# A graph network on one core: the first pass keeps the edge layer's output in HBM, and the message stage reads it back

## The edit

The first pass stores the ReLU output of each pair of halves (96 rows of 1024 values, 393,216 bytes) in a table in HBM. Its outputs go round eight tiles in place of four, and a tile is written again only after its store has landed. The message stage loads the edge columns of each half (96 rows of 512 values, 196,608 bytes) from that table into one of four buffers. Its own loads of edge attributes, the matmuls with `w_edge` and their ReLU are gone. Some tiles share memory now (`h`, `dst_i` and `g_far` lie in `ea` and `g_dst`), so the message stage begins only when the last store has landed. On SyncE, the node numbers of the windows are read in one call for each half instead of one by one. A renamed helper and its two further callers, which compute what they did before, are left out of the diff below.

```diff
@@ -71,6 +71,7 @@
     x1_tab = nc.dram_tensor("x1", [n_pad, C], F32, kind="Internal").ap()
     lo_tab = nc.dram_tensor("lo", [his * P, 1], I32, kind="Internal").ap()
     sq_tab = nc.dram_tensor("sq", [chunks, P], F32, kind="Internal").ap()
+    feat_tab = nc.dram_tensor("edge_rows", [groups, C, 2 * COLS], F32, kind="Internal").ap()
 
     with ExitStack() as ctx:
         def maker(c, prefix=""):
@@ -127,13 +128,12 @@
             part_i = sb1("part_i", [P, 1], I32)
             tile_i = sb1("tile_i", [P, his], I32)
             g_dst = sb1("g_dst", [P, 2, NEAR, C])
-            g_far = sb1("g_far", [P, HALF, C])
+            g_far = g_dst[:].rearrange("p s u c -> p (s u) c")
             g_cols = sb1("g_cols", [C, 2, COLS])
-            feat = sb1("feat", [C + 1, COLS])
+            feat = sb1("feat", [C + 1, SLOTS, COLS])
             ea = sb1("ea", [P, 2, COLS])
             xc = sb1("xc", [C + 1, 2, COLS])
-            h = sb1("h", [C, COLS])
-            h4 = [h[:], feat[0:C, :], g_cols[:, 0, :], g_cols[:, 1, :]]
+            h = ea[0:C, 0, :]
             st = sb1("st", [C, 2 * groups, 6])
             ones = sb1("ones", [P, P])
             x_win = sb1("x_win", [XP, 2, HALF, XW, C])
@@ -142,8 +142,10 @@
             ident_w1 = sb1("ident_w1", [C, 2 * C])
             shifts = sb1("shifts", [C, C + 2])
             firsts = dinv[:]
-            dst_i = sb1("dst_i", [XP, COLS], I32)
+            dst_i = ea[0:XP, 1, :].bitcast(I32)
             hot_x = sb1("hot_x", [P, XW, COLS])
+            h_pairs = [feat[0:C, 0:2], feat[0:C, 2:4], g_cols[:], hot_x[0:C]]
+            h_edge = [h_pairs[i // 2][:, i % 2, :] for i in range(2 * SLOTS)]
             node_w = sb1("node_w", [P, XW])
             far = sb1("far", [P, 1])
             far_i = sb1("far_i", [1, 1], I32)
@@ -178,7 +180,7 @@
             ea_in, ea_used, e_relu, e_stat = (pair(k, 2 * SLOTS) for k in ("ea_in", "ea_used", "e_relu", "e_stat"))
             turned = pair("turned"); d_sum = pair("d_sum")
             src_cols = pair("src_cols"); dst_cols = pair("dst_cols")
-            mea_in = pair("mea_in", SLOTS); e_layer = pair("e_layer"); feat_set = pair("feat_set")
+            h_out = pair("h_out", SLOTS); feat_in = pair("feat_in", SLOTS)
             xc_in = pair("xc_in"); n_layer = pair("n_layer"); n_relu = pair("n_relu"); n_stat = pair("n_stat")
             pre = pair("pre"); msg_set = pair("msg_set"); stored = sem("stored")
             x_win_in = pair("x_win_in"); dst_in = pair("dst_in"); hot_x_set = pair("hot_x_set")
@@ -187,7 +189,7 @@
             p_shift = sem("p_shift"); p_bad = sem("p_bad"); p_mean = sem("p_mean")
             p_var = sem("p_var"); passed = sem("passed"); sp_passed = sem("sp_passed"); p_rows = sem("p_rows")
 
-            ps_t, ps_d, ps_e, ps_n, ps_p, ps_s = bank[0], bank[1], bank[2:4], bank[4], bank[5:7], bank[7]
+            ps_t, ps_d, ps_n, ps_p, ps_s = bank[0], bank[1], bank[4], bank[5:7], bank[7]
             ps_pre = [bank[2], bank[3], bank[4], bank[5]]
             halves = 2 * groups
             first_loads = [(w_edge[32 * k:32 * k + 4, :], a["W_edge"]) for k in range(SLOTS)]
@@ -211,6 +213,10 @@
             def in_all(s):
 
                 return (halves - s + 2 * SLOTS - 1) // (2 * SLOTS)
+
+            def pairs_in_all(k):
+
+                return (groups - k + SLOTS - 1) // SLOTS
 
             def edge_sums(eng, step, more=0, looped=True):
 
@@ -295,7 +301,7 @@
                 def edge_stats(s, it):
                     dve.wait_ge(e_relu[s], it + 1)
                     V.bn_stats(st[:, bass.ds(it * (2 * SLOTS) + s, 1), :].rearrange("p a k -> p (a k)"),
-                               h4[s % SLOTS]).then_inc(e_stat[s], 1)
+                               h_edge[s]).then_inc(e_stat[s], 1)
                     if peeled(it) and it == 0 and s == 2 * SLOTS - 1:
                         dve.wait_ge(p_far, 1)
                         step(V.tensor_scalar(far[:], ps_s[:, 0:1], 1.0, None, ALU.min))
@@ -311,7 +317,7 @@
                 for s in range(2 * SLOTS):
                     dve.wait_ge(e_stat[s], in_all(s))
 
-                step(V.bn_stats(st[:, halves - 1, :], h4[(halves - 1) % SLOTS][:, 0:last_cols]), "e_stats")
+                step(V.bn_stats(st[:, halves - 1, :], h_edge[(halves - 1) % (2 * SLOTS)][:, 0:last_cols]), "e_stats")
                 step(V.bn_aggr(mv[:, 0, :], st[:].rearrange("p a k -> p (a k)")))
                 step(V.tensor_scalar(sc[:, 0, 0:1], mv[:, 0, 1:2], EPS, None, ALU.add))
                 step(V.reciprocal(sc[:, 0, 0:1], sc[:, 0, 0:1]), "e_var")
@@ -374,6 +380,9 @@
                 def hots(b, i):
 
                     q = i % 2
+                    if peeled(b) and b == 0 and i == 0:
+                        for k in range(SLOTS):
+                            dve.wait_ge(h_out[k], 16 * pairs_in_all(k))
                     if later(b) or i:
                         dve.wait_ge(d_sum[1 - q], nth_of(b, i - 1) if i else b * (IN_BLOCK // 2))
                     dve.wait_ge(dst_in[q], nth_of(b, i) * 16)
@@ -386,7 +395,7 @@
 
                 def node_stats(b, i):
                     dve.wait_ge(n_relu[i % 2], nth_of(b, i))
-                    V.bn_stats(st[:, bass.ds(b * IN_BLOCK + i, 1), :].rearrange("p a k -> p (a k)"), h[:]).then_inc(n_stat[i % 2], 1)
+                    V.bn_stats(st[:, bass.ds(b * IN_BLOCK + i, 1), :].rearrange("p a k -> p (a k)"), h).then_inc(n_stat[i % 2], 1)
 
                 def columns(b, i):
                     dve.wait_ge(d_sum[i % 2], nth_of(b, i))
@@ -517,27 +526,38 @@
                     if peeled(it) and it == 0 and s == 2 * SLOTS - 1:
                         for to, of in loads:
                             sp.dma_start(to, of).then_inc(nodes_in, 16)
+                    if s % 2 == 1 and later(it):
+                        edge_layer_out(s // 2, it - 1)
+
+                def edge_layer_out(k, it):
+                    for s in (2 * k, 2 * k + 1):
+                        sp.wait_ge(e_relu[s], it + 1)
+                    pair_at = it * SLOTS + k
+                    if not peeled(it):
+                        pair_at = sp.snap(pair_at)
+                    sp.dma_start(feat_tab[bass.ds(pair_at, 1), :, :].rearrange("o c e -> (o c) e"),
+                                 h_pairs[k].rearrange("c k e -> c (k e)")).then_inc(h_out[k], 16)
+
                 prepass(sp, edge_stats)
+                for pair_at in range(groups - SLOTS, groups):
+                    edge_layer_out(pair_at % SLOTS, pair_at // SLOTS)
                 sp.wait_ge(edges_in, 16 * len(end_loads))
-
-                def edge_features(half):
-
-                    s, it = half
-                    ats = [it * (SLOTS * COLS) + (s + k) * COLS for k in range(2)]
+                for s in range(2 * SLOTS):
+                    sp.wait_ge(ea_used[s], in_all(s))
+
+                def features(s, it):
+                    pair_at = it * (SLOTS // 2) + s // 2
                     if not peeled(it):
-                        ats = [sp.snap(at) for at in ats]
-                    for k, at in enumerate(ats):
-                        if not there((s + k, it)):
-                            continue
-                        if peeled(it) and it == 0:
-                            sp.wait_ge(ea_used[s + k], in_all(s + k))
-                            sp.wait_ge(ea_used[s + k + SLOTS], in_all(s + k + SLOTS))
-                        else:
-                            sp.wait_ge(e_layer[k], nth((s + k, it - 1)))
-                            if not peeled(it):
-                                sp.sem_inc(sp_passed, 1)
-                        sp.dma_start(ea[32 * (s + k):32 * (s + k) + 5, 0, :], a["eaT"][:, bass.ds(at, COLS)]).then_inc(mea_in[s + k], 16)
-                edge_features((0, 0))
+                        pair_at = sp.snap(pair_at)
+                    if peeled(it) and it == 0 and s == 0:
+                        for k in range(SLOTS):
+                            sp.wait_ge(h_out[k], 16 * pairs_in_all(k))
+                        sp.wait_ge(steps, when["e_stats"])
+                    if later(it):
+                        sp.wait_ge(pre[s % 2], nth((s, it - 1)))
+                        if not peeled(it):
+                            sp.sem_inc(sp_passed, 1)
+                    sp.dma_start(feat[0:C, s, :], feat_tab[bass.ds(pair_at, 1), :, s % 2 * COLS:(s % 2 + 1) * COLS].rearrange("o c e -> (o c) e")).then_inc(feat_in[s], 16)
 
                 def messages(s, it):
                     here, last_one, two = (s, it), ago(s, it, 1), ago(s, it, 2)
@@ -547,13 +567,11 @@
                     more = at + skip
                     if not peeled(it):
                         at, more = sp.snap(at), sp.snap(more)
-                    lows = [sp.value_load(ends_i[0:1, 1, bass.ds(it * (SLOTS * HALF) + s * HALF + u, 1)], min_val=0, max_val=n_pad - 1)
-                            for u in range(near(s), HALF)]
```

(40 more changed lines are left out.)

## The computation

```python
def _mlp(h, W, b, gamma, beta):
    h = jax.nn.relu(h @ W + b)
    mu = jnp.mean(h, axis=0)
    var = jnp.mean(jnp.square(h - mu), axis=0)
    return gamma * (h - mu) * jax.lax.rsqrt(var + EPS) + beta

# L0: x [50000, 96], edge_attr [50000, 4], W_edge [4, 96], W_msg [288, 96]
node_feat = _mlp(x, W_node, b_node, g_node, beta_node)
edge_feat = _mlp(edge_attr, W_edge, b_edge, g_edge, beta_edge)
message = jnp.concatenate([x[row], x[col], edge_feat], axis=1)
message = _mlp(message, W_msg, b_msg, g_msg, beta_msg)
agg = jax.ops.segment_sum(message, col, num_segments=N)
x = _layernorm(x + agg + node_feat)
# L1: two graph convolutions on the same edges, each with a prelu
x = _layernorm(x + L1(x, edge_index))
```

## The kernel as it stood

| | |
|---|---|
| median of three runs | 2284.8 us |
| lowest and highest | 2245.1 and 2294.73 us |
| the profiled execution | 2281.55 us |
| its span | 2279.7 us |
| TensorE busy | 1991.5 us (87%) |
| VectorE busy | 1494.0 us (66%) |
| GpSimd busy | 1366.4 us (60%) |
| ScalarE busy | 894.3 us (39%) |
| mean DMA rate | 170 GB/s |

### One profiled run, no edit

One profiled execution on the slowest core, in us unless ns is written; L12 is line 12 of the kernel. 1 busy time (PEld: TensorE's weight loads), 2 busy tenths in 40 slices (PEclk: granted clock), 3 DMA queues, 4 the chain that ended last, 5 costly groups with the idle time before them and its releaser, 6 DMA issues. The chain is left out here.

```text
span 2279.7 us, 52339 instructions
## 1 busy us (share of the span) xinstructions
PE 1991.5 (87%) x14240; PEld 1752.5 (77%) x14240; DVE 1494.0 (66%) x5739; ACT 894.3 (39%) x2945; POOL 1366.4 (60%) x1485
## 2 busy tenths in 40 slices
PE   8889999999999569999993788888874799998997
PEld 4577787878787458888882778878874799998997
DVE  8734666655656869999993566565664566666665
ACT  6413332322223137777772121121221344444544
POOL 6666777766631013333335777777773777777772
PEclk9969999997889779999996998998997899999999
DMA  2336676655645247777773777777774899898896
GB/s 63 92 99 155 166 172 156 168 146 142 147 115 135 63 135 226 226 224 224 226 226 104 171 178 179 179 179 178 181 179 99 192 218 219 217 219 215 218 220 154
DMA packets 567276, 387.78 MB, mean 170 GB/s; under 512 B 365041, under 2 KB 512649, under 8 KB 567006
## 3 DMA queue, kind: packets, MB, share of 16 engines
q1 hardware_dynamic: 356908, 224.37, 37.7%
q0 software_dynamic: 53440, 101.51, 19.3%
q10 hardware_dynamic: 156658, 58.70, 9.8%
HBM read 248.79 MB, written 135.55 MB: 169 GB/s over the span
## 5 line engine op out<-in xcount | busy, mean ns | idle before, releaser
L1171 POOL DMA_INDIRECT l_g_rows<-z,ends_i x784 | 747.5, 953 | 276.3 <-issue 238.5
L1252 DVE TENSOR_SCALAR l_hot<-iota_i,l_win 96x128 f32<-96x128 int32 x1568 | 334.6, 299 | 339.3 <-DMA l_win<-rows 332.4
L1332 PE MATMUL bank<-ident,z_res 128*96 128x128 f32 x1568 | 334.3, 297 | 169.7 <-DVE l_hot L1252 168.8
L585 POOL DMA_INDIRECT msg<-in_x,ends_i x392 | 371.1, 947 | 124.7 <-issue 119.2
L1332 PEld LDWEIGHTS bank<-ident,z_res 128*96 128x96 f32 x1568 | 227.7, 176 | 190.9 <-DVE l_hot L1252 142.4
L1333 PE MATMUL bank<-l_hot,l_win 97*96 97x128 f32 x1568 | 323.1, 289 | 0.0
L1334 PE MATMUL bank<-l_hot,l_win 96*96 96x128 f32 x1568 | 321.5, 288 | 0.0
L947 POOL DMA_DIRECT2D x<-l_x_rows x98 | 73.6, 751 | 335.3 <-ACT l_x_rows L1107 335.3
L1389 ACT ACTIVATE z_res<-bank,dinv 128x96 f32<-128x96 f32 x392 | 101.2, 341 | 415.4 <-PE bank L1343 415.4
L393 DVE COPY g_cols<-bank 96x512 f32<-96x512 f32 x98 | 67.3, 687 | 258.6 <-PE bank L696 245.9
L1333 PEld LDWEIGHTS bank<-l_hot,l_win 97*96 97x96 f32 x1568 | 234.8, 177 | 0.0
(11 more groups left out here) (213 smaller groups left out, 4143.8 us busy)
## 6 DMA issues: line engine op xcount, KB each, us to landing
l_win<-rows SPq DMA_DIRECT2D x1176, 73.5 KB, 2.1
rows<-l_g_rows SPq DMA_DIRECT2D x196, 192.0 KB
x_win<-in_x SPq DMA_DIRECT2D x294, 72.0 KB
rows<-msg ACTq DMA_DIRECT2D x49, 392.0 KB
xc<-in_xT SPq DMA_DIRECT2D x98, 192.0 KB
l_xc<-in_xT SPq DMA_DIRECT2D x98, 192.0 KB, 3.4
x<-l_x_rows POOLq DMA_DIRECT2D x98, 192.0 KB, 2.9
z<-z_res POOLq DMA_DIRECT2D x98, 192.0 KB, 3.6
```

The costliest lines, as they stand in the source:

```text
L585: nc.gpsimd.indirect_dma_start(msg[:, c, 0:C], None, a["x"], bass.IndirectOffsetOnAxis(ends_i[:, 0, c:c + 1], axis=0)).then_inc(gathered[g ...
L1171: nc.gpsimd.indirect_dma_start(g_rows[:, h % GS, u, :], None, z_of, bass.IndirectOffsetOnAxis(ends_i[:, 0, c:c + 1], axis=0)).then_inc(gat ...
L1252: V.tensor_scalar(hot[0:XP, h % 2, u * XW + w, :], iota_i[0:XP, :], float((h * HALF + u) * P), win[0:XP, s, u, w, DST:DST + 1], ALU.add, A ...
L1332: T.matmul(to, z_res[:, h * HALF + u, :], ident[:], start=True, stop=False)
```

## Measured

The edit cost 2.4% of the run time.

The changed kernel takes 2319.36 us (median of four runs, 2316.7 to 2322.66); the kernel before, on the same chips, takes 2268.02 us. The ratio is 1.0241 with a 95% interval of 1.0187 to 1.0294: slower for certain, though the interval doesn't settle whether by more than 2%. Forecast were about 2268 us, a small gain on the 2285 us of the first three runs of the kernel before.

A forecast was written before the change was run, and what follows sets the result against it. GpSimd's gathers (12.5 us a pair) bound the message stage while gathering ahead, TensorE its last pairs, the statistics the first pass. Sum: 2285 - 30 - 8 + 20 + 3 = 2270 us; predicted 2268 us, range 2232 to 2300.

The forecast's parts named there:

- to give 35 us back: Message stage: 30 us gained while GpSimd gathers ahead and 8 us in the last pairs, less 3 us for later landings.
- The first pass costs about 20 us: First pass: about 15 us for storing 196,608 bytes a half beside the gathers, 5 us until the last store is read back.
- The loads of the message stage cost about 3 us: Message stage: added loads bring the DMA share from 0.65 to about 0.78, costing a few us of later landings.
- GpSimd's gathers, 12.5 us for a pair, bound the stage: Message stage: TensorE would need about 12 us a pair, the gathers still 12.5, so not all 55 us come back.
- 30 us while it gathers ahead: Message stage, 42 pairs: only GpSimd's 25.0 us of waiting for TensorE, scaled to about 30 us, can come back.
- 8 us behind that: Message stage, last seven or so pairs: TensorE alone sets the pace, 1.1 us a pair saved, about 8 us.
- TensorE is as close a bound: Message stage: TensorE, busy for 176 of 180 us, nearly ties with GpSimd's gathers.
- The way to the slower side: Slow first-pass stores (50 us more) and delayed `dst_i` and windows lose the 38 us: about 2335 us; slower by over 2%: 0.08.

## Review

### Why the prediction was wrong

The forecast was 2268 us (2232 to 2300); measured were 2319.36 us, against 2268.02 us before, a ratio of 1.0241 (1.0187 to 1.0294).

**The main cause.** The first pass became 24.1 us longer, nearly as forecast, and the message stage, which was to give 35 us back, gave nothing: 684.2 us against 676.5 us. Its new loads of edge columns, 196,608 bytes for each half, go out on SyncE's queue ahead of the windows of x, which TensorE needs next. The windows come late, TensorE waits and then runs at the lower clock, and the work taken from it gives nothing back. Two runs show it. With the same loads cut to a sixth of their bytes, and issued at the same place, the message stage fell from 684.2 to 644.8 us and the kernel to 2271.11 us. With all bytes kept, but the windows issued first and both kinds of columns behind them, the stage fell to 631.4 us and the kernel to 2256.41 us, 63 us less than the changed kernel. So the same bytes cost time ahead of the windows and not behind them. The reordering also issues the windows about 1.1 us earlier in each half; how the 52.8 us of the stage divide between the two is open. The Trainium skill's page "DMA: Bandwidth & Descriptors" (Queues, rings and completion order) says that on each DMA engine descriptors are consumed in ring order; the traces agree: with fewer bytes ahead of them and the same issue, the last window landed 3.6 us (median) after its issue had ended in place of 4.4 us.

**How much of that is the edge columns'.** Moved alone behind the windows they gave back 22.7 us of the stage (661.5 us); the other 30.1 us came when the node layer's columns went behind as well. The kernel before has the node layer's columns ahead of its windows too, and its last window landed 2.8 us (median) after its issue had ended. With its windows first its stage measured 649.0 us against 676.5 us, but that difference is one of the clock: the trace of the kernel before has two stretches of 27.3 us at half clock with TensorE busy throughout, which cost about 27 us and which no other trace has in this stage.

**Step by step:**

- *The first pass costs about 20 us.* Right: its last statistics start 24.1 us later. The reason was given as bytes alone. With the stores cut to a sixth of their bytes 15.4 us went away and 8.7 us stayed. What stayed looks like issue, which no run tested by itself: SyncE took 1.48 us for each pair's two loads and one store, with hardly a wait, where the two blocks of statistics take 1.34 us.
- *The loads of the message stage cost about 3 us, since the DMA share only goes from 0.65 to about 0.78.* This is the step that failed. The share over the whole stage went from 0.58 to 0.72, less than was allowed for, and yet the loads cost 39.4 us of it by the run with a sixth of their bytes. A mean share says how full the DMA engines are, and nothing of what stands in front of the one transfer that TensorE needs next.
- *GpSimd's gathers, 12.5 us for a pair, bound the stage, so that of TensorE's 55 us only about 38 come back: 30 us while it gathers ahead, 8 us behind that.* The bound is real, but neither kernel was at it: while it gathered ahead, GpSimd waited for TensorE for 48.1 us in the kernel before and 53.8 us in the changed one, and for 9.3 and 8.6 us once the windows came first. (The 25.0 us read from 30.5 pairs scale to 34 us for 42 pairs, not 30.) The split was wrong. With the windows first in both kernels the part with gathers took 530.4 us before and 529.0 us after, so that nearly nothing comes back there, and 16 us come back behind it: 17.6 us of the stage in all, not 38.
- *TensorE is as close a bound, since it is busy for 176 of 180 us.* Half right: later in the same stage its busy time held the two stretches at half clock, and one wait of 10.0 us, of the 25.0 us that GpSimd waited from 200 to 600 us, fell into the first of them. That wait was read as what less work on TensorE would give back.
- *The way to the slower side* was named (three transfers to issue for each pair hold the first pass at over 1.2 us a half, and `dst_i` and the windows land later, 2335 us), but given a chance of 0.08. The later landings of the windows happened; the first pass took 0.91 us a half, from 0.67 us.

### What to carry to other kernels

Before a large load is added to a queue, list what stands on that queue between the wait that releases an urgent small load and that load's own issue. If the new one goes ahead of it, the cost is a delay on the critical path, which the mean DMA share doesn't show; columns that have two or four buffers can go last. And when work is taken from an engine, look first for the next bound (here gathers of 1.25 us, ten for each pair), because only the distance to it can be gained. Before two single traces are compared, compare their granted clocks: a stretch at half clock in one of them looks like a gain of the other.

### What the runs showed of the hardware that was not expected

Short waits cost TensorE more than their length. In the changed kernel's message stage TensorE did as many matmuls as with the windows issued first (4204 in both), but was busy for 610.05 us against 576.10 us: 34 us are slower matmuls, and 19 us more are idle time (74.2 against 55.3 us). The changed kernel's stage has 25 stretches at the lower clock, 164 us in all, and each came shortly after a pause of TensorE of about 1 us or more; with the windows first there are 13, 106 us in all. Behind one wait of 1 us the next 16 matmuls took 3.48 us, where the kernel before took 1.91 us for 16 of them.

The lower clock also came without any pause. In one trace of the kernel before it was granted for 27.3 us twice, with TensorE busy for all of these 27.3 us and at the full clock before. In the other seven traces the message stage has no such stretch. The two cost this one execution about 27 us, an estimate from half of 54.6 us. What starts them is open. The kernel before also took 2245.48 us at a mean granted clock of 0.931 in one run and 2278.3 us at 0.915 in another on the same chip.

The waits charged to the windows were a poor measure of the harm. They were 111.8 us in the changed kernel, and 101.4, 66.6 and 55.7 us in stages of 661.5, 644.8 and 631.4 us. (These sums count the waits of weight loads and matmuls both, so that one wait can count twice.)
